# A spectral convolution on one core: the first image's rows sent in one go, and the ring at a new address

**Profiler page.** How to read it: one execution, slowest core, us unless ns; L and a number is a source line. 1 busy time by engine, 2 the same in 40 slices (tenths; PEclk the granted TensorE clock), 3 DMA queues, 4 the chain that set the end, 5 groups by cost and what they waited for, 6 DMA issues and landing times.

```text
span 146.2 us, 5196 instructions
## 1 busy us (share of the span) xinstructions
PE 119.0 (81%) x2292; PEld 67.9 (46%) x2292; DVE 80.2 (55%) x170; ACT 39.5 (27%) x91; POOL 52.7 (36%) x82
## 2 busy tenths in 40 slices
PE   6564899999999999996959987794999977879500
PEld 5211253635445363644649954553566543535200
DVE  0037055969696968778780365362767646424400
ACT  3004002030211111429641123232334432323200
POOL 8991000536869699958878000000000000000000
PEclk9999599999999999999999999999999999999975
DMA  3999999999999999300000000569699999999996
GB/s 112 358 328 342 348 300 347 352 350 352 347 347 350 350 376 405 118 0 4 2 0 4 4 4 29 191 210 341 222 333 340 340 345 337 347 342 346 340 343 225
DMA packets 34839, 37.04 MB, mean 253 GB/s; under 512 B 1162, under 2 KB 34132, under 8 KB 34816
## 3 DMA queue, kind: packets, MB, share of 16 engines
q1 hardware_dynamic: 34816, 36.70, 76.7%
HBM read 19.92 MB, written 16.78 MB: 251 GB/s over the span
## 4 chain that ended last, share of the span: by engine, by line
PE 70%; issue 6%; DMA 5%; SPq 4%; DVE 4%; ACT 3%; POOL 1%; DVEq 0%
PE ps L536 20%; PE ps L376 19%; PE ps L394 9%; DMA x_ring<-x 5%; PE ps L517 5%; PE ps L471 5%; PE ps L497 4%; PE ps L420 2%; PE ps L412 2%; ACT mixin L584 2%; PE ps L424 2%; SPq L321 2%; PE ps L404 1%; SPq L330 1%; SPq L328 1%
## 5 line engine op out<-in xcount | busy, mean ns | idle before, releaser
L376 PE MATMUL ps<-x_ring,k_lt 64*64 64x512 f32 x256 | 33.6, 625 | 5.6 <-DMA x_ring<-x 5.6
L717 DVE STREAM_TRANSPOSE y_sb<-ps 128x1024 f32<-128x1024 f32 x16 | 20.0, 1250 | 22.6 <-PE ps L376 22.6
L536 PE MATMUL ps<-cols,k_inv 128*64 128x330 f32 (+1 forms) x192 | 30.2, 463 | 0.2 <-DVE cols L817 0.2
L536 PEld LDWEIGHTS ps<-cols,k_inv 128*64 128x64 f32 x192 | 13.4, 136 | 13.0 <-issue 4.6
L567 DVE COPY x_ring<-ps 128x330 f32<-128x330 f32 (+1 forms) x24 | 12.5, 522 | 9.0 <-PE ps L536 8.9
L567 ACT COPY x_ring<-ps 128x330 f32<-128x330 f32 (+1 forms) x24 | 11.1, 463 | 18.6 <-PE ps L536 15.9
L394 PEld LDWEIGHTS ps<-y_sb,k_t 64*64 64x64 f32 x512 | 14.1, 133 | 4.4 <-issue 4.3
L394 PE MATMUL ps<-y_sb,k_t 64*64 64x128 f32 x512 | 15.8, 272 | 0.0
L376 PEld LDWEIGHTS ps<-x_ring,k_lt 64*64 64x64 f32 x256 | 8.4, 137 | 13.9 <-issue 8.4
L365 PE MATMUL ps<-idle 128*128 128x256 f32 x36 | 11.0, 450 | 1.2 <-DVE idle L686 1.2
L864 POOL TENSOR_TENSOR row_prod<-data,row_coef 128x80 f32<-128x80 f32 x16 | 5.4, 357 | 17.4 <-ACT row_coef L617 17.2
(11 more groups left out here) (71 smaller groups left out, 133.4 us busy)
## 6 DMA issues: line engine op xcount, KB each, us to landing
x_ring<-x SPq DMA_DIRECT2D x32, 512.0 KB, 8.3
out<-x_ring SPq DMA_DIRECT2D x16, 640.0 KB, 5.8
out<-x_ring SPq DMA_DIRECT2D x8, 768.0 KB, 6.4
w_sb<-mix_w SPq DMA_DIRECT2D x2, 960.0 KB, 9.9
k_inv<-inv SPq DMA_DIRECT2D x1, 354.0 KB, 10.8
k_basis<-basis SPq DMA_DIRECT2D x1, 272.0 KB
k_t<-t SPq DMA_DIRECT2D x1, 256.0 KB, 7.0
k_coef<-coef SPq DMA_DIRECT2D x4, 25.4 KB
```

Source lines behind the costliest of these rows:

```text
L376: last = mm(ps[64 * m:64 * m + 64, 2 * hs + g, :], k_lt[64 * g:64 * g + 64, 64 * r:64 * r + 64], x_ring[64 * g:64 * g + 64, u, k:k + 4, r, ...
L536: last = mm(ps[64 * g:64 * g + 64, B_F[k % 3], 0:nt * NW], inv(O_LH + s * H + r * H // 2, (1, H // 2)), cols[:, u, 6 * g:6 * g + nt, :], s ...
L717: nc.vector.transpose(view(y_sb[:, n % 2, 0, 8 * hs, 0:1], (KINDS, 8), (KINDS * HC, 4), (1, 32)), view(ps[:, 2 * hs, 0:1], (1, 1024))).the ...
```

**Old kernel.**

| | before |
|---|---|
| median of three runs | 147.54 us (147.45 to 148.08) |
| the profiled execution | 148.01 us, span 146.2 us |
| TensorE matmul busy | 119.0 us (81%) |
| VectorE busy | 80.2 us (55%) |
| ScalarE busy | 39.5 us (27%) |
| GpSimd busy | 52.7 us (36%) |
| HBM read, written | 19.92 MB, 16.78 MB |

**Computes.**

```python
x = _L0_conv_ref(x, ...)   # x is (8, 32, 128, 128): 3x3 taps made from the means of x, sums per group
x = _L1_conv_ref(x, w1)
...
x_ht = dht_2d(x)                                   # Hartley transform of each plane
out_ht[:, :, :20, :20] = compl_mul2d(x_ht[:, :, :20, :20], w1)   # mix the 32 channels
y = dht_2d(out_ht) / (H * W)
y = gaussian_smoothing_4d(y)                       # blur over images, channels, rows, columns
return y * mask                                    # mask keeps the low quarter of the columns' frequencies
```

**Change tried.** A tile of 384 bytes per partition is put ahead of the ring, so that the ring begins at a multiple of 512 bytes. For image 0, the second half of the rows moves on TensorE to right behind the turn of image 1, and the copies of its chunks (4 on ScalarE; 3 and 5 on VectorE) move in the same way. Nothing is added to the work or taken from it.

```diff
         RING = 3
+
+        sb("spacer", [128, 96])
         x_ring = sb("x_ring", [H, RING, HC, 2, H])
...
                 if n == 0:
                     to_rows(0, 0, 0)
                     turn(1)
+                    to_rows(0, 0, 1)
                     await_modes(1)
...
-                to_rows(n, n % 2, 1)
+                if n:
+                    to_rows(n, n % 2, 1)
...
                 if n == 0:
                     modes_step(1, 1)
+                    rows_step(0, (4,))
...
-                rows_step(n, (4,))
+                if n:
+                    rows_step(n, (4,))
...
                 if n == 0:
                     modes_step(1, 1)
+                    rows_step(0, (3, 5))
...
-                rows_step(n, (3, 5))
+                if n:
+                    rows_step(n, (3, 5))
```

**After the run.** The kernel now needs 2.7% less time.

The kernel became faster: 143.88 us (143.21 to 145.51, four runs) against 147.81 us on the same chip, a ratio of 0.973 (95% interval 0.966 to 0.980). The profiled execution took 143.52 us with a span of 141.7 us.

What follows compares the result with a forecast made beforehand. The stores were taken to set the end, by when they become continuous and how fast they go. 147.54 us less a net gain of 0.6 us gave 146.9 us, range 145.4 to 148.2 us.

Steps and rivals of the forecast that it cites:

- the part that was given nothing: The ring's new address: it changes no packet size, and at 341 GB/s nothing was expected of it.
- the stores bound the end: From 109 to 143 us the DMA engines are full, and the last bytes land just before the span ends.
- the step that failed: The continuous stores at the end were taken to run at 341 GB/s, with nothing expected of the ring's new address.
- the standstill of 2.4 us: Stores at 94 to 97 us wait for image 0's second half of rows; moving about 1.85 us of matmuls closes it.
- a longer second one: If the 2.07 us stay, stores restart at about 104 us as before, and the gain is zero.
- the net gain: Taken as 0.6 us on the whole time, an estimate between 0 and 2.07 us.
- image 1's first rows come at the same place: In TensorE's order nothing is removed, so image 1's first rows were to come no sooner.
- the copies of image 1 on VectorE: With the change they were said to stand behind the shares of image 3 on VectorE.
- The supposition behind that empty time: TensorE's 2.07 us in the turn of image 3: supposedly an instruction fetch, shrinking if full DMA queues cause it.
- the first piece: TensorE's earlier empty time of 0.87 us, which may grow as stores now overlap it.
- The opposite ending that was named: The 0.87 us stall grows to 2.07, the later one stays, image 1 moves back 1.2 us: 148.7 us; slower: chance 0.16.

Runs made afterwards that it cites:

- the spacer alone: Only the 384-byte tile ahead of the ring, old order, against the kernel before: 146.42 us, ratio 0.976; repeated, 146.52 us, ratio 0.971.
- the whole change, second time: Ring moved and new order together, measured again against the kernel before: 143.21 us, ratio 0.953.

**Why the prediction was wrong.**

The main cause of the gain is the part that was given nothing. The prediction said that the ring's new address changes no packet size and that nothing was to be expected of it. In fact the kernel before kept its ring 128 bytes past a multiple of 256, and its stores ran at 341 GB/s; on a multiple of 256 they run at 380. With only the 384-byte tile ahead of the ring, in the old order, the kernel took 0.971 of the time of before (0.963 to 0.979). With the ring 224 bytes past a multiple of 256 the rate was 340 GB/s, and on a multiple of 256 that is none of 512 it was 379, in the same order of work. That the stores bound the end was read rightly from the DMA share of 1.03; the step that failed took their rate as given, where it hung on this kernel's layout. From the final restart of the stores (the moment from which they stay continuous) to the end of the span it is 42.3 us before and 39.5 us with the ring moved, in either order: 2.8 us. At 341 and 380 GB/s the 13.9 MB that are left there take 40.8 and 36.6 us, 4.2 us less; the rest was lost at the very end, where the DMA share fell away earlier ahead of the end of the span than before (with the change 0.52 from 138 to 140 us and 0.04 in the last 1.7 us of 141.7; before 1.05 from 142 to 144 us and 0.43 in the last 2.2 us of 146.2).

The Trainium skill, page DMA: Bandwidth & Descriptors, section How a descriptor splits into AXI transactions, says that a descriptor which does not start at a multiple of 256 bytes gets a first transaction from the boundary below, whose extra bytes are moved and not used. That the boundary is one of 256 bytes is what the runs show (379 GB/s on it, 341 off it). By the page's counting, an estimate, 1 KB costs 32 beats on the boundary, 36 at 128 bytes past it and 39 at 224; the first step, a factor of 1.125, is near the measured 381 / 341 = 1.117, but the second is not there: 340 GB/s at 224 bytes past where the count would make it 313. So the boundary is shown here, and what a packet that straddles it pays for is not.

The order's part was seen but sized wrong. The prediction held that the standstill of 2.4 us before image 0's last two stores would close, which it did, and that most of it would come back as a longer second one; it put the net gain at 0.6 us. The new order alone took 0.978 of the time of before (0.966 to 0.990), and from the first store to the final restart it is 10.3 us with it and 12.9 without. The trace says where about 2.5 us came from. Before, TensorE waited 0.64 us for the copy of image 1's modes between the turn of image 1 and its columns:

```profile
90.69 0.02 issue
90.72 0.52 DVE modes L562
91.24 0.09 issue
```

The moved half of image 0's rows, 1.82 us of matmuls, now covers that copy, a gain that the prediction missed. And the empty time of TensorE, in which it waits for nothing that the profile shows, went in the turns of images 2 and 3 (the step that mixes channels and images into the modes of one image) from 0.87 to 0.03 and from 2.07 to 1.08 us, 1.83 us together. The first of these follows the order: it was 0.87 to 1.14 us in the three profiled executions in the old order and at most 0.17 us in the five in the new one. The second does not follow it alone: it was 1.79 to 2.07 us in the old order, and in the new one 1.08 us twice, under 0.2 us twice, and 1.95 us with the ring 224 bytes past a multiple of 256. So this part of the order's gain varied between executions, for a reason that is not shown. Mainly because of the covered copy and the 0.84 us in the turn of image 2 the step "image 1's first rows come at the same place" failed: they came about 1.9 us sooner after the first store. (A smaller misreading: the copies of image 1 on VectorE, said to stand behind the shares of image 3 "now", stood there before as well, with 1.42 us of shares from 96.41 us and the next copy at 97.75 us.)

The supposition behind that empty time was borne out in one half only. The prediction took it for an instruction fetch, and asked whether full DMA queues hold it up, with a risk that the first piece would grow once the stores overlap it. The order in time speaks for the fetch. Behind 85 us the chains of the eight profiled executions hold 18 pieces of empty time over 0.5 us, and each of them ends 1.2 to 1.6 us after a 16 KB packet has landed on q8, which the profile lists as an instruction queue. Before, such a packet began at 98.78 us and landed at 99.66, and the 2.07 us ended at 101.21. With the order alone the packet ahead of the turn of image 2 had landed at 91.85 us, 1.3 us ahead of that turn, which held no empty time; before, it had landed at 92.33 us, when the turn had just begun. So the moved rows seem to have covered a fetch as well. No run changed the fetches, so this is read from the traces and not tested. Full queues are not what the traces show: the packet ahead of the 2.07 us took 0.88 us, that ahead of the 1.08 us with the change 0.88 us as well, and with the order alone the turn of image 2 ran at 93 to 94 us with the DMA share at 1.05. What sets the moment at which such a packet begins is open.

The opposite ending that was named, a time of 148.7 us from longer empty time, came about in no run: that piece of empty time was at most 0.17 us in the new order.

Finally, the size of the whole: side by side with the spacer alone, in five rounds, the whole change took 0.953 of the time of before (0.946 to 0.959) and the spacer alone 0.971, so the two parts add up. The first comparison showed only 0.973. Both kernels moved between the two: among the executions that the ratios compare, the whole change has a median of 143.52 us in the first and 141.78 us in the second, the kernel before 147.54 and 149.08 us. For the whole change the two profiled executions, of 143.52 and 140.56 us, say where they part. Of the 3.0 us between them 1.8 us lie ahead of the first store (92.0 and 90.2 us), and 1.1 us lie between it and the restart (10.2 and 9.1 us), where one has 1.08 us of empty time in the turn of image 3 and the other hardly any. The fall of the granted clock to 0.50 at 72 to 74 us is not the reason: both had it, and in a pair of executions that agree up to there it cost 0.05 us. But at 15 to 20 us the clock was 0.68 in the first and 1.00 in the second. That this earlier fall is the cause of the 1.8 us was not tested. Why the kernel before took longer on the other chip is not shown.

**What to carry to other kernels.**

Where transfers bound a stage, look up the start address of the tile they read or write before taking their rate as given: here a tile whose rows of 1 KB began off a multiple of 256 bytes cost 10% of the rate, and 128 bytes of padding repaired it. When work is moved ahead of a wait, count also the wait that it covers, not only the transfer that starts sooner. When a ratio is smaller than the traces suggest, run the parts beside the whole on one chip. When two executions differ in the granted clock, find the moment from which one of them is late before putting the delay down to the clock.

**What the runs showed of the hardware.**

- The rate of 1 KB packets hung on the start within 256 bytes: 380 GB/s on a multiple, 340 to 341 at 128 and at 224 bytes past it. The loads gained too, 349 GB/s before and 384 after in the stretch of 34 to 44 us, without moving the end of that stage, where TensorE was busy for all of the 10 us in both.
- With the ring at the old address, TensorE also had empty time in the later turns and columns (0.99, 1.70 and 1.03 us before; 1.54, 1.42 and 0.76 us with the order alone; 0.99, 1.42 and 1.31 us at 224 bytes past), and in the five profiled executions with the ring on a multiple of 256 the chain shows none there over 0.3 us. It cost nothing here, since the stores bound that stretch; why it goes with the address is open. Each of these pieces, too, ended 1.2 to 1.5 us after a 16 KB packet on the instruction queue q8 had landed.
- A fall of TensorE's granted clock to 0.50 (1.2 GHz) near 72 us came in six of the eight profiled executions; in the one after it lasted 3.4 us. In two executions TensorE had been busy alike ahead of it, 2.57 and 2.56 of the 4 us from 66 to 70 us; in the first the clock fell (the whole change, second time), and in the second it did not (the spacer alone). What decides it was not tried.
- A fall nearer the start went with a later first store. Where the granted clock of the stretch from 15 to 20 us was 1.00 the first store moved at 90.1 to 90.9 us (three executions), and where it was 0.54 to 0.69 at 91.0 to 93.5 us (five executions). The execution before and the one after both belong to the second kind.
